# The first attention of a Flamingo-like block: written out, steps filled evenly, scores ahead of weighing, and sums inverted while compact

## What was changed

All batches are written out (no hardware loop). In a step the scores of step k + 2 now stand ahead of the weighing of step k, and each step carries one extra piece at most: keys at 0, 2, 6, values at 1, 3, 5, 7, image at 4, 8, 10, the sums at 9, the projection at 11. The image is made one batch ahead and no longer two. The exponentials have three places and no longer two, the context three slots and no longer two, the sums' copy four and no longer two. The value tile is 18 columns wide in place of 32 with zeros, so its clearing goes. The sums of a pair are first picked into a compact 112 x 16 tile (TensorE), inverted there (VectorE), widened (ScalarE), spread (TensorE), and multiplied on VectorE in place of GpSimd. Key parts are put in place one by one as each is ready, and not all six after the third.

```diff
-    VALUE_STEPS, IMAGE_STEPS, PAIR_STEP = (1, 2, 3, 4), (5, 7, 9), 5
+    KEYS_AT, VALUES_AT, IMAGE_AT_ = (0, 2, 6), (1, 3, 5, 7), (4, 8, 10)
+    PICK_AT, SPREAD_AT, PROJECT_AT = 9, 9, 11
...
-        VS = [sb(f"vs{s}", [KP, KT, PAIRS, 32]) for s in range(2)]
-        CT = [sb(f"ct{s}", [KA, NK]) for s in range(2)]
+        VS = [sb(f"vs{s}", [KP, KT, PAIRS, VW]) for s in range(2)]
+        CT = [sb(f"ct{s}", [KA, NK]) for s in range(3)]
...
-        UE, RD, UN = (sb(n, [128, 2, QV]) for n in ("ue", "rd", "un"))
+        spare = qn[:, :].rearrange("p (s n) -> p s n", s=2)
+        weights_at = [P[:, 0, :], P[:, 1, :], spare[:, 0, :]]
+        wide = spare[0:2 * NQ, 1, 0:512].rearrange("p (n c) -> p n c", n=2)
+        UE, UN, RC = sb("ue", [128, 4, QV]), sb("un", [128, 2, QV]), sb("rc", [2 * NQ, 4, 4])
...
-            for r in range(6):
-                body(Batch(None, r))
-            with eng.Fori(1, 4) as turn_:
-                for r in range(6):
-                    body(Batch(turn_, r))
-            for r in range(24, B):
+            for r in range(B):
                 body(Batch(None, r))
...
+                def pick_sums(b):
+                    pe.wait_ge(S["u_copied"], b.lin(1, 2))
+                    u = of_pair(b)
+                    for c in range(4):
+                        mm = nc.tensor.matmul(ps[0:2 * NQ, 5, 4 * c:4 * c + 4],
+                                              u[:, c // 2, c % 2 * 2 * NQ:(c % 2 + 1) * 2 * NQ],
+                                              core.ident[:, DH:128:32], start=True, stop=True)
+                    mm.then_inc(S["sums_picked"], 1)
...
                 def spread_sums(b):
-                    pe.wait_ge(S["u_copied"], b.lin(1, 2))
-                    for j in range(2):
-                        mm = nc.tensor.matmul(of_head(ps[:, 5, 0:2 * QV], j), core.sum_row[:, j, :],
-                                              of_head(UE[:, :, :].rearrange("p s n -> p (s n)"), j),
-                                              start=True, stop=True)
+                    pe.wait_ge(S["sums_widened"], pair(b) * 2 + 2)
+                    for c in range(4):
+                        mm = nc.tensor.matmul(ps[:, 5, c * 2 * NQ:(c + 1) * 2 * NQ],
+                                              wide[:, c // 2, c % 2 * 128:(c % 2 + 1) * 128],
+                                              core.ident[0:2 * NQ, 0:2 * NQ], start=True, stop=True)
...
                     for k in range(KT):
-                        weigh(b, k)
                         if k + 2 < KT:
                             score(b, k + 2)
                         elif (b + 1).there():
                             score(b + 1, k + 2 - KT)
-                        if k < 3 and (b + 2).there():
-                            make_keys(b + 2, k)
...
+                        weigh(b, k)
+                        if k in KEYS_AT and (b + 2).there():
+                            make_keys(b + 2, KEYS_AT.index(k))
+                        if k in VALUES_AT and (b + 1).there():
+                            bank5_empty(b + 1, VALUES_AT.index(k))
+                            make_values(b + 1, VALUES_AT.index(k))
+                        if k in IMAGE_AT_ and (b + 1).there():
+                            make_image(b + 1, IMAGE_AT_.index(k))
...
-                nc.vector.reciprocal(RD[:, s, :], ps[:, 5, s * QV:(s + 1) * QV]).then_inc(S["sums_inverted"], 1)
+                    nc.vector.reciprocal(RC[:, :, :].rearrange("p c g -> p (c g)"), ps[0:2 * NQ, 5, 0:16]
+                                         ).then_inc(S["sums_inverted"], 1)
```

More of the change, by code:

```diff
@@ L557, in in_parts @@
             src = rest
-NORMED_SIGNALS = ["w_in", "q_turned", "q_split", "q_zeroed", "keys_zeroed", "rows_zeroed", "values_zeroed", "ones_row",
-                  *(f"q_in{n}" for n in range(6)), "ctx_in0", "ctx_in1", "keys_made", "keys_first", "keys_rest",
-                  "keys_second", "keys_third", "keys_in0", "keys_in1", "keys_in2", "values_made",
+NORMED_SIGNALS = ["w_in", "q_turned", "q_split", "q_zeroed", "keys_zeroed", "rows_zeroed", "sums_zeroed", "ones_row",
+                  *(f"q_in{n}" for n in range(6)), "ctx_in0", "ctx_in1", "ctx_in2", "keys_made", "keys_first",
+                  "keys_rest", "keys_second", "keys_third", "keys_in0", "keys_in1", "keys_in2", "values_made",
                   "values_copied", "img_scaled", "img_rounded", "img_made", "img_seen", "img_out0", "img_out1",
-                  "img_out2", "scored", "exped", "weighed", "u_copied", "sums_spread", "sums_inverted",
-                  "u_normed", "projected", "out_added"]
+                  "img_out2", "scored", "exped", "weighed", "u_copied", "sums_picked", "sums_inverted",
+                  "sums_widened", "sums_spread", "u_normed", "projected", "out_added"]
 def attention_normed(core, L, qn, bo, rk, bit, image):
@@ L594, in attention_normed, with batches, pair @@
         first = Batch(None, 0)
-        def batches(eng, body):
-            for r in range(6):
+        def batches(body):
+            for r in range(B):
                 body(Batch(None, r))
-            with eng.Fori(1, 4) as turn_:
-                for r in range(6):
-                    body(Batch(turn_, r))
-            for r in range(24, B):
-                body(Batch(None, r))
[L606 to L626, removed]
+        def pair(b):
+            return b.r // 2
         def columns(c):
@@ L634, in key_bank, with of_pair @@
         def key_bank(c):
-            return ps[:, 6 + c % 2, 0:500]
+            return ps[:, (6, 7, 7)[c], 0:500]
         def image_bank(c):
-            return ps[:, 6 + (c + 1) % 2, 0:500]
+            return ps[:, (6, 6, 7)[c], 0:500]
+        def of_pair(b):
+            return UE[:, b.r % 4:b.r % 4 + 2, :]
         def load_context(eng, b):
[L642 to L646, removed]
+            if b.r >= 3:
+                eng.wait_ge(S["values_made"], b.lin(4, -8))
+                eng.wait_ge(S["img_scaled"], b.lin(3, -6))
+            eng.dma_start(CT[b.r % 3][0:DC, :], d["ctxT"][b.r:b.r + 1, 0:DC, :]
+                          .rearrange("o p n -> (o p) n")).then_inc(S[f"ctx_in{b.r % 3}"], 16)
         with nc.Block() as block:
@@ L650, in _, with place_keys, store_image @@
             def _(sp):
[L651 to L662, removed]
-                def body(b):
-                    if (b + 2).there():
-                        place_keys(b + 2)
-                        store_image(b + 2)
+                def place_keys(b, part):
+                    made = (S["keys_first"], S["keys_second"], S["keys_third"])[part]
+                    sp.wait_ge(made, b.lin(3, 3))
+                    for u, (p, _) in enumerate(PRODUCTS):
+                        if p == part:
+                            sp.dma_start(KS[b.r % 3][u:NPROD * PF:NPROD, 0:PAIRS * NK], kparts[b.r % 2][part][:, :]
+                                         ).then_inc(S[f"keys_in{b.r % 3}"], 16)
+                def store_image(b, c):
+                    sp.wait_ge(S["img_seen"], b.lin(3, c + 1))
+                    sp.dma_start(image.first[b.r:b.r + 1, :, columns(c)]
+                                 .rearrange("o p n -> (o p) n"), IO[c][:, :]).then_inc(S[f"img_out{c}"], 16)
+                def body(b):
+                    if b.r and (b + 1).there():
+                        place_keys(b + 1, 2)
+                    store_image(b, 2)
+                    if (b + 1).there():
+                        store_image(b + 1, 0)
+                    if (b + 2).there():
+                        place_keys(b + 2, 0)
+                    if (b + 1).there():
+                        store_image(b + 1, 1)
+                    if (b + 2).there():
+                        place_keys(b + 2, 1)
                 sp.dma_start(turn[:, :], d["turn"]).then_inc(S["w_in"], 16)
@@ L674, in _ @@
                 load_context(sp, first + 1)
+                load_context(sp, first + 2)
                 sp.wait_ge(S["keys_zeroed"], 1)
+                for part in range(3):
+                    place_keys(first, part)
+                for c in range(2):
+                    store_image(first, c)
                 sp.wait_ge(S["rows_zeroed"], 2)
[L677 to L681, removed]
+                for part in range(3):
+                    place_keys(first + 1, part)
+                batches(body)
                 for c in range(3):
@@ L738, in _ @@
                     place_queries(first + n)
-                batches(pool, body)
-                norm(Batch(None, B - 2))
+                batches(body)
             @block.tensor
@@ L745, in make_keys @@
                     if c == 0:
-                        pe.wait_ge(S[f"ctx_in{b.r % 2}"], uses(b, 2, 16))
+                        pe.wait_ge(S[f"ctx_in{b.r % 3}"], b.r // 3 * 16 + 16)
                     if c == 2:
[L748 to L751, removed]
+                        pe.wait_ge(S["keys_rest"], b.lin(3, 2))
+                    elif b.r >= 2:
```

(115 more changed lines are left out.)

113 lines of the change are left out of this document (54 added, 59 removed).

## The program it belongs to

```python
q, k, v = project(query, Wq, bq), project(key, Wk, bk), project(value, Wv, bv)
q, k = l2norm(q), l2norm(k)                  # query and key normalised, then cut into 16 heads
...
attn = softmax(scores, axis=-1)              # over 1500 context rows
out  = einsum(attn, v) @ Wo + bo
out  = layernorm(query + out) * ln_gamma + ln_beta
# the third attention later starts with an int8-rounded product of the same context:
qx = clip(round(ctx / i_scale), -128, 127);  vis = qx @ ternary(W_d2v)
```

## Baseline

| | before |
|---|---|
| time, median of 3 (lowest, highest) | 4529.12 us (4526.77, 4539.6) |
| span of the profiled execution | 4528.5 us |
| PE busy, whole span | 3764.9 us (83%) |
| DVE, ACT, POOL busy, whole span | 2775.7, 2053.0, 1442.9 us |
| first attention, 300 to 900 us: L802 and L789 (PE) | 193.7 us and 183.4 us busy |
| first attention, 300 to 900 us: L765 and L751 (PE, values and keys) | 96.6 us and 84.9 us busy |
| first attention, 500 to 600 us: PE busy, granted clock | 84.09 us, 0.90 |
| first attention, 300 to 400 us: PE busy, granted clock | 93.73 us, 0.97 |

### Profiler output for the unedited kernel

The page is one execution under the profiler, slowest core; times in us unless marked ns, Lnnn a source line. Parts: engine busy times, 40 slices in busy tenths (PEclk is TensorE's granted clock), DMA queues, the critical chain, the costliest instruction groups (busy, mean ns, idle before and its releaser), DMA issues. The chain is left out here.

```text
span 4528.5 us, 87018 instructions
## 1 busy us (share of the span) xinstructions
PE 3764.9 (83%) x33054; PEld 2482.9 (55%) x33054; DVE 2775.7 (61%) x3532; ACT 2053.0 (45%) x2923; POOL 1442.9 (32%) x1905
## 2 busy tenths in 40 slices
PE   7389888971828999998999998759957699989996
PEld 7156656651514666664666665347723366656663
DVE  8566556644425555543555552467644799989993
ACT  7156666650202443442333333146422377767762
POOL 0264444403042323222222221012200665656630
PEclk9689999995957999997999999879979699999997
DMA  6167566624522333322223331011000566757640
GB/s 170 39 141 158 129 150 143 149 61 163 205 42 66 90 86 82 83 71 64 70 81 80 85 83 44 9 52 46 15 17 14 125 149 157 159 133 157 149 110 14
DMA packets 197067, 434.65 MB, mean 96 GB/s; under 512 B 45707, under 2 KB 98877, under 8 KB 196588
## 3 DMA queue, kind: packets, MB, share of 16 engines
q1 hardware_dynamic: 122196, 338.87, 29.8%
q0 software_dynamic: 38912, 47.06, 4.9%
q10 hardware_dynamic: 35616, 43.97, 3.6%
HBM read 244.72 MB, written 32.67 MB: 61 GB/s over the span
## 5 line engine op out<-in xcount | busy, mean ns | idle before, releaser
L1446 DVE TENSOR_REDUCE L_mp<-ps 112x2 f32<-112x1000 f32 x384 | 458.1, 1198 | 517.0 <-PE ps L1268 513.4
L1305 PE MATMUL ps<-L_p,L_cn 125*97 125x448 f32 x1536 | 639.2, 538 | 0.0
L1429 ACT ACTIVATE L_p<-ps 125x896 f32<-125x896 f32 x384 | 352.2, 917 | 614.8 <-PE ps L1293 541.3
L2116 ACT ACTIVATE L_p<-L_p 125x896 f32<-125x896 f32 x384 | 364.7, 950 | 228.0 <-DVE L_p L2169 227.4
L2152 DVE TENSOR_REDUCE L_mp<-ps 112x2 f32<-112x1000 f32 x384 | 455.4, 1190 | 6.5 <-PE ps L1929 6.5
L911 ACT ACTIVATE L_p<-ps,rk 125x896 f32<-125x896 f32 x384 | 385.8, 1005 | 161.5 <-PE ps L789 142.5
L2169 DVE SCALAR_TENSOR_TENSOR L_p<-ps,xn 125x896 f32<-125x896 f32 x384 | 414.5, 1081 | 40.5 <-PE ps L1948 29.1
L1291 PE MATMUL ps<-L_qh,L_ch 97*125 97x448 f32 x768 | 386.1, 503 | 14.1 <-DMA L_qh<-L_mc 14.1
L1305 PEld LDWEIGHTS ps<-L_p,L_cn 125*97 125x97 f32 x1536 | 250.4, 163 | 205.8 <-issue 165.9
L1929 PE MATMUL ps<-L_ks,L_qs 96*128 96x500 bf16 x768 | 236.2, 392 | 62.4 <-DVE L_mp L2152 50.6
L1292 PE MATMUL ps<-L_ql,L_ch 96*125 96x448 f32 x768 | 284.5, 370 | 0.0
(11 more groups left out here) (525 smaller groups left out, 7239.1 us busy)
## 6 DMA issues: line engine op xcount, KB each, us to landing
L_ks<-L_k_part SPq DMA_DIRECT2D x288, 375.0 KB, 9.0
L_ks<-L_k_first SPq DMA_DIRECT2D x96, 375.0 KB, 6.2
moe_w<-in_L_w SPq DMA_DIRECT2D x64, 512.0 KB
L_cn<-in_ctxN SPq DMA_DIRECT2D x32, 568.4 KB
cs_ct<-in_ctxT SPq DMA_DIRECT2D x32, 562.5 KB, 4.3
L_raw<-in_ctxT SPq DMA_DIRECT2D x32, 562.5 KB
L_cr<-in_ctxT POOLq DMA_DIRECT2D x32, 562.5 KB, 5.0
L_ch<-in_ctxT POOLq DMA_DIRECT2D x32, 562.5 KB, 4.5
```

What stands on the lines that cost most here:

```text
L1305: mm = nc.tensor.matmul(U[:, a, :], CN[s][:, j, :], P[:, n % 2, a * HALF:(a + 1) * HALF], start=(j == 0), stop=(j == KT - 1))
L1429: nc.scalar.activation(two(P[:, n % 2, :]), SB[n % 2], ACT.Exp).then_inc(S["exped"].sem, 1)
L1446: nc.vector.tensor_reduce(mp[:, 2 * k:2 * k + 2], ps[0:TT, bank:bank + 2, 0:500], AX.X, ALU.max).then_inc(S["chunk_maxed"].sem, 1)
L2116: nc.scalar.activation(two(P[0:KP, n % 3, :]), two(P[0:KP, n % 3, :]), ACT.Exp).then_inc(S["exped"], 1)
```

## A guess before measuring

TensorE was taken to bound the first attention, losing time to short waits. Gain: 90 us from faster batches, less some 10 for new waits, plus some 7 from the start, 87 in all: 4529 - 87 = 4442 us, range 4418 to 4482.

## On the chip

Change in run time: -2.3%.

The kernel after takes 4430.61 us (4425.60 to 4434.27, 4 runs) against 4534.11 us (4526.77 to 4539.60, 4 runs) before: a ratio of 0.9771, with a 95% interval of 0.9754 to 0.9788, or 103.5 us less. The prediction was 4442 us, with a range of 4418 to 4482 us.

The account below looks back on a forecast made before the run.

Parts of the forecast that it names:

- Floor of a batch: First attention: a batch without a wait takes 19.7 us; 20.4 us expected for the 30 full batches, 23.4 us now.
- The image wait: First attention, each even batch: image matmul waits 2.29 us for VectorE's two 1550 ns reciprocals, then weighing runs at lower clock.
- The reciprocals shrink: VectorE in the first attention: reciprocals cut to 16 columns, claimed to remove the image wait; no separate size given.
- The seams of the loop: Hardware loop in the first attention: TensorE stands 8.97 us at a seam, three or four times; writing it out removes this.
- The even filling: Steps of the first attention: one extra piece each, so no empty steps at the exponential's 1005 ns pace; no separate size.
- The shorter start: Start of the first attention: second batch's image no longer stands ahead of the first scores, some 7 us gained.
- Ten us for new waits: First attention: some 10 us taken off the 90 us gain for waits that the new order makes.
- The rival: Straight code supplied late: 8.97 us stop and some 2 us slow per pair, 4618 us; chance 0.03 for slower by over 0.3%.

## Afterwards

### Why the prediction was right in its time and mechanism, and which steps of it missed

The time came out 11 us below the predicted 4442 us and inside the range. The direction and the main mechanism, short waits of TensorE with a slow clock behind them, were right; the seams, the start and the reserve for new waits were mis-sized, and the part of the reciprocals was only half understood. Part of the closeness is luck: the gain was to be 87 us and was 103.5 us, from a time before that was itself 5 us higher than the one predicted from, and some 9 us of it fall outside the stage, where the time varies by 24 us between traces anyway.

**The main cause.** TensorE bounds the stage, and before it stood for short waits that recurred in each pair of batches, above all 2.3 us at the image behind VectorE's reciprocal; behind 9 of 12 such image waits it then ran for 3 to 7 us at the lower clock. From 300 to 800 us it was busy for 441 us at a granted clock of 0.94 before, and for 499.7 us at 1.00 after. Of the 103.5 us measured, 24.8 us come with writing out the loop alone, 48.5 us more with making the two reciprocals of a pair short in that kernel (a run that left out part of the inversion), and in the stage alone, of 94.6 us, the two give 21.3 and 50.1. The 23.2 us of the stage that are left come with the other edits together, and were not taken apart from that side. Putting the extra pieces back into bunched steps costs the kernel after 24.0 us, which is of this size, but it is not shown to be the same time: those waits are for VectorE, while the old kernel with short reciprocals waited for exponentials (11.4 us), with no releaser shown (13.8 us) and once for a late DMA of the image (7.7 us).

**Floor of a batch: right.** The prediction read 19.7 us from one quiet batch and took 20.4 us with the new pieces, though the 0.3 us that it named for them makes 20.0 us; the other 0.4 us have no source. From the first weighing to the start of the last batch's, 31 batches take (871.36 - 246.56) / 31 = 20.2 us after, and (965.21 - 247.34) / 31 = 23.2 us before: 93 us less, where 90 were predicted ahead of the reserve.

**The image wait: right in mechanism.** VectorE had a 1.54 us reciprocal ahead of a rounding, and the rounding itself was stretched from 0.42 to 1.24 us beside GpSimd's multiplication, which the prediction did not see. TensorE waited 2.29 us and then ran at a clock of 0.52 for six us; after three of the twelve such waits the clock stayed at 1.00. The Trainium skill, "TensorE: Matmul & The Clock Gate", Part 1, gives the engine two rates, 2.4 GHz when it has been busy and 1.2 GHz otherwise; the trace agrees, with 1.00 ahead of the wait and about half behind it.

**"The reciprocals shrink" as what removes it: only half right.** In the kernel before with the loop written out, shortening them gave 48.5 us. In the kernel after VectorE has room for the full length: with two full reciprocals added behind the roundings it took 4430.1 us (stage 3.2 us longer), and with them ahead of the roundings 4437.4 us (stage 7.4 us longer). Their results were used nowhere, so these two runs test the time on VectorE and not the whole old chain. Moving the full reciprocals behind the roundings in the kernel before with the loop written out gave nothing (4507.1 us against 4508.6 us), as the copy of the sums then waited for its slot, of which there were two, and TensorE for the copy, 2.96 us in most pairs. The inversion was one link in a chain (spread, invert, multiply, free the slot) that closed in every pair, with image roundings on one side and a full slot on the other. Shortening the inversion was enough there: the recurring image wait went and no wait for the copy took its place. The kernel after also gives the chain room, with four slots and no GpSimd in it; whether room alone would do is not shown, as four slots in the kernel before were not tried.

**The seams of the loop: mis-sized.** The prediction counted three or four of 8.97 us; there are two (8.97 and 7.9 us), since a loop of three turns goes back twice. With the loop alone written out the kernel took 24.8 us less. A third stop, of 8.32 us near the start of the stage, was VectorE waiting for the DMA of an image piece; it stayed with the loop written out and is gone in the kernel after, a gain that the prediction has no term for.

**The even filling: right in sign, now with a size.** With the pieces bunched as before, the kernel after took 4454.6 us. The reason given, steps running at the pace of the exponential, was not it: in the kernel before TensorE's waits for the exponential came to 3.7 us, and in the bunched kernel it waited for VectorE, 0.5 us at the image and 0.4 us at the third key piece in each batch, 25.7 us from 300 to 900 us.

**The shorter start: wrong.** Seven us were to come from it. From the first DMA of the stage to the first weighing it took 247.34 - 186.55 = 60.8 us before and 246.56 - 185.01 = 61.6 us after, and 59.4 to 61.4 us in the five other kernels with the new start. The second batch's image is gone from the start, but ScalarE still had the last key piece to split and a 1.28 us table load ahead of the first exponential, and TensorE waited 2.96 us for it.

**Ten us for new waits: not needed.** TensorE's waits in the stage after sum to some 7 us, and most of that is at the start and the end. The 7 us of the start that did not come and these 10 us that were not needed nearly cancel, which is luck and flatters the sum.

**The rival: did not happen.** Straight code was to starve TensorE for 9 us in each pair (4618 us). In the stage of the kernel after TensorE has no idle time without a releaser. The kernel before has nine (14.9 us in all, of 0.9 to 2.2 us), with and without the hardware loop around them, and with the loop written out ten (12.8 us). So they are not peculiar to straight code; what they are, and what makes them go in the kernel after, no run shows.

**Scores ahead of weighing and three places: worth nothing in this kernel.** With both undone the kernel after took 4422.3 us, and its stage was 5.0 us shorter. The prediction rightly gave them no term.

### What to carry to other kernels

When one engine is the bound and shows short waits that recur, price each with the slow stretch that may follow it: in the pair shown above, 2.3 us of idle cost another 2.2 us or more at the lower clock (three steps of 1.76 us in place of 1.02 us). That was the longest such stretch; most lasted 3 to 4 us, and behind one wait in four there was none. Before shortening the operation that the wait names, follow the whole chain that it sits in, up to the buffer that it sets free, and move it to see where the wait reappears; work spread evenly over the steps can make its length on the engine matter little, and more slots may too, which was not tried by itself. A set of changes made together holds parts that do nothing, and undoing them one at a time is what tells, because here a reciprocal's length that cost 48.5 us in the old kernel cost 3 to 7 us of the stage in the new one. Parts measured by adding them to the old kernel and parts measured by taking them out of the new one need not add up.

### What the runs showed of the hardware

- A wait of 2.29 us within otherwise dense work was followed by a fall of the granted clock from 1.00 to 0.52 over the following 6 us. Of 12 such waits (2.28 to 2.35 us) 9 were followed by a fall and 3 were not, and of 11 waits of 2.96 to 3.25 us in another kernel 10 were. Waits of 0.4 and 0.5 us, two in each batch, left it at 1.00.
- A rounding of 96 x 500 from SBUF to bf16 on VectorE took 1.24 us in place of 0.42 us beside a 128 x 448 multiplication on GpSimd, 14 times out of 14. In the kernel after, where VectorE does that multiplication itself, the longest is 0.52 us. The Trainium skill, "GPSIMD Engine Reference", section 1, says that GpSimd's SBUF interfaces are shared with VectorE, with contention when VectorE's instruction runs in a 2-port mode or has two SBUF inputs. The stretch in these rows agrees with that sharing; the rounding has one SBUF input, and no run here shows its mode.
- When the hardware loop turned back, ScalarE stood for 8.35 us with nothing that the profile shows it waiting for; with the loop written out there was no such stop.
- A reciprocal of 128 x 224 took 1.55 us, one of 112 x 16 took 0.24 us.
